# Cross attention: attention weights transposed by half tiles of 64 rows into two banks, output projection moved behind the context product

## The edit

The weights of a batch are turned in one go, directly behind its successor's scores: every 128x128 piece as two transposes of 64 rows x 128 columns, the upper 64 rows of both units into bank 0, the lower into bank 1. ScalarE copies bank 0, VectorE bank 1, each when all 16 are done. The keys of the next batch are turned behind the weights, from step 2 on, and so ScalarE's high half stands behind the exponentials of unit 0, and VectorE's low half behind its copy of the weights. The projection and the turn of the normed rows stand behind the context product on TensorE; VectorE's and ScalarE's own work for these keeps its place.

```diff
@@ -503,7 +503,8 @@
 
         turn_ps, context_ps = ps("turn_ps", [P, 512]), ps("context_ps", [P, 512])
         score_ps = ps("score_ps", [P, NJ, 2, 512])
-        weight_ps = [ps(f"weight_ps{n}", [P, 512]) for n in range(NJ)]
+        weight_ps = [ps(f"weight_ps{r}", [P, 512]) for r in range(2)]
+        HROWS = P // 2
         project_ps = turn_ps[:, 0:D]
         inverse_ps = context_ps[:, NJ * P:2 * NJ * P].rearrange("p (j q) -> p j q", j=NJ)
 
@@ -531,6 +532,9 @@
         def turn_at(b):
 
             return normal_at(b - 1)
+
+        def turned_half(b, r):
+            return weights_t[b % 2][:, :, :, :, r * HROWS:(r + 1) * HROWS].rearrange("p e c j q -> p (e c) j q")
 
         everything = 16 * (2 + len(EXPERT_SMALL) + len(EXPERT_SPREAD))
 
@@ -570,12 +574,18 @@
                                          start=term == 0, stop=term == 2, skip_group_check=True)
                 last.then_inc(s["scored"], 1)
 
-            def turn_weights(u):
-                pe.wait_ge(s["weighed"], u + 1)
-                until(pe, s[f"weights_t{u % NJ}_ready"], u // NJ)
-                for e in range(2):
-                    for c in range(LC):
-                        last = pe.transpose(weight_ps[u % NJ][:, (e * LC + c) * P:(e * LC + c + 1) * P], weights[u % NW][:, e, c * P:(c + 1) * P], ident[:, :])
+            def turn_weights(b):
+
+                pe.wait_ge(s["weighed"], NJ * (b + 1))
+                until(pe, s["weights_t0_ready"], b)
+                until(pe, s["weights_t1_ready"], b)
+                for j in range(NJ):
+                    for e in range(2):
+                        for c in range(LC):
+                            to = ((j * 2 + e) * LC + c) * HROWS
+                            for r in range(2):
+                                half = slice(r * HROWS, (r + 1) * HROWS)
+                                last = pe.transpose(weight_ps[r][:, to:to + HROWS], weights[(NJ * b + j) % NW][half, e, c * P:(c + 1) * P], ident[half, half])
                 last.then_inc(s["weights_turned"], 1)
 
             def turn_keys(b):
@@ -587,6 +597,21 @@
                     pe.transpose(turn_ps[:, c * P:(c + 1) * P], keys[:, b, c, :, :].rearrange("p e d -> p (e d)"), ident[:, :])
                 pe.matmul(turn_ps[:, LC * P:LT], last_key[:, b, :, :].rearrange("p e d -> p (e d)"), ident[:, 0:2],
                           start=True, stop=True).then_inc(s["keys_turned"], 1)
+
+            def project(i, b):
+                pe.wait_ge(s["context_ready"], BT * (i + 1))
+                pe.wait_ge(s["keys_low_ready"], min(b + 2, B))
+                for a in range(NP):
+                    last = pe.matmul(project_ps, context[i % 2][:, a, :, :].rearrange("p b s -> p (b s)"), omap[:, a, :], start=a == 0, stop=a == NP - 1,
+                                     skip_group_check=True)
+                last.then_inc(s["projected"], 1)
+
+            def turn_rows(i, b):
+                pe.wait_ge(s["rows_ready"], i + 1)
+                pe.wait_ge(s["keys_low_ready"], min(b + 2, B))
+                for c in range(DC):
+                    last = pe.transpose(project_ps[:, c * P:(c + 1) * P], rows[:, c * P:(c + 1) * P], ident[:, :])
+                last.then_inc(s["rows_turned"], 1)
 
             first.tensor(pe)
             first.turns_free(pe)
@@ -599,27 +624,12 @@
                     turn_keys(1)
                 if batch(b) is not None:
                     score(NJ * b + 1)
-                if b > 0 and batch(b + 1) is not None:
+                if b == 1:
+                    turn_keys(2)
+                if batch(b - 1) is not None:
+                    turn_weights(b - 1)
+                if b > 1 and batch(b + 1) is not None:
                     turn_keys(b + 1)
-                if batch(b - 1) is not None:
-                    turn_weights(NJ * (b - 1))
-                if batch(b - 1) is not None:
-                    turn_weights(NJ * (b - 1) + 1)
-                if project_at(b) is not None:
-                    i = project_at(b)
-                    pe.wait_ge(s["context_ready"], BT * (i + 1))
-                    pe.wait_ge(s["keys_low_ready"], min(b + 2, B))
-                    for a in range(NP):
-                        last = pe.matmul(project_ps, context[i % 2][:, a, :, :].rearrange("p b s -> p (b s)"), omap[:, a, :], start=a == 0, stop=a == NP - 1,
-                                         skip_group_check=True)
-                    last.then_inc(s["projected"], 1)
-                if turn_at(b) is not None:
-                    i = turn_at(b)
-                    pe.wait_ge(s["rows_ready"], i + 1)
-                    pe.wait_ge(s["keys_low_ready"], min(b + 2, B))
-                    for c in range(DC):
-                        last = pe.transpose(project_ps[:, c * P:(c + 1) * P], rows[:, c * P:(c + 1) * P], ident[:, :])
-                    last.then_inc(s["rows_turned"], 1)
                 if batch(b - 2) is not None:
                     done = b - 2
 
@@ -641,13 +651,17 @@
                                              weights_t[done % 2][:, e, c, :, :].rearrange("p j r -> p (j r)"), start=False, stop=c == LC - 1,
                                              skip_group_check=True)
                     last.then_inc(s["summed"], 1)
+                if project_at(b) is not None:
+                    project(project_at(b), b)
+                if turn_at(b) is not None:
+                    turn_rows(turn_at(b), b)
 
         def scalar(act):
             def weigh(u):
                 b, j = divmod(u, NJ)
                 act.wait_ge(s["peak_ready"], u + 1)
 
-                until(act, s["weights_turned"], u - NW + 1)
+                until(act, s["weights_turned"], b - NW // NJ + 1)
                 until(act, s["left_over_ready"], u - NW + 1)
                 until(act, s["inverted"], u - NS + 1)
                 for e in range(2):
@@ -670,14 +684,16 @@
                     done = b - 3
                     act.wait_ge(s["summed"], done + 1)
                     act.activation(inverse_sb[:, :, :], inverse_ps, ACT.Copy).then_inc(s["inverse_copied"], 1)
-                if batch(b + 1) is not None:
+                if b < 2:
                     high_keys(b + 1)
                 if batch(b) is not None:
                     weigh(NJ * b)
+                if b > 1 and batch(b + 1) is not None:
+                    high_keys(b + 1)
                 if batch(b - 1) is not None:
-                    act.wait_ge(s["weights_turned"], NJ * (b - 1) + 1)
+                    act.wait_ge(s["weights_turned"], b)
                     until(act, s["summed"], b - 2)
-                    act.activation(weights_t[(b - 1) % 2][:, :, :, 0, :], weight_ps[0][:, :].rearrange("p (e c q) -> p e c q", e=2, c=LC), ACT.Copy).then_inc(s["weights_t0_ready"], 1)
+                    act.activation(turned_half(b - 1, 0), weight_ps[0][:, :].rearrange("p (j m q) -> p m j q", j=NJ, q=HROWS), ACT.Copy).then_inc(s["weights_t0_ready"], 1)
                 if batch(b) is not None:
                     weigh(NJ * b + 1)
                 if turn_at(b) is not None:
@@ -773,12 +789,14 @@
                     low_keys(1)
                 if batch(b) is not None:
                     find_peak(NJ * b + 1)
-                if b > 0 and batch(b + 1) is not None:
+                if b == 1:
+                    low_keys(2)
+                if batch(b - 1) is not None:
+                    dve.wait_ge(s["weights_turned"], b)
+                    until(dve, s["summed"], b - 2)
+                    dve.tensor_copy(turned_half(b - 1, 1), weight_ps[1][:, :].rearrange("p (j m q) -> p m j q", j=NJ, q=HROWS)).then_inc(s["weights_t1_ready"], 1)
+                if b > 1 and batch(b + 1) is not None:
                     low_keys(b + 1)
-                if batch(b - 1) is not None:
-                    dve.wait_ge(s["weights_turned"], NJ * b)
-                    until(dve, s["summed"], b - 2)
-                    dve.tensor_copy(weights_t[(b - 1) % 2][:, :, :, 1, :], weight_ps[1][:, :].rearrange("p (e c q) -> p e c q", e=2, c=LC)).then_inc(s["weights_t1_ready"], 1)
                 if batch(b) is not None:
                     invert(NJ * b)
                     invert(NJ * b + 1)
```

## The program it belongs to

```python
q_r = einsum('bshq,hqr->bhsr', rope(q_big), W_qr)
k_r = einsum('bld,hdr->bhlr', kv_r, W_kr)          # kv_r: rotated context, 257 rows of 64
attn = softmax(einsum('bhsr,bhlr->bhsl', q_r, k_r), axis=-1)
ctx_c = einsum('bhsl,bld->bhsd', attn, kv_r)        # the context product
ctx_lat = einsum('bhsd,hkd->bhsk', ctx_c, w_kc_kv)
x = x + ctx_lat.transpose(0, 2, 1, 3).reshape(B, S, H * K) @ Wo.T
```

## Where the time went without the edit

| | before |
|---|---|
| median of 3 runs | 400.73 us (399.5 to 421.09) |
| profiled execution, its own time | 399.96 us |
| span of the slowest core (core 2) | 397.8 us |
| busy: PE, DVE, ACT, POOL | 371.7, 265.5, 214.3, 193.9 us |
| 120 to 140 us: PE, DVE, ACT busy in 20 us | 18.80, 12.99, 12.47 us |
| granted clock, 108 to 175 us | 1.00 |
| the eight cores' spans | 395.5 to 397.8 us |

### One profiled run, no edit

One profiled execution on the slowest core, in us unless ns is written; L12 is line 12 of the kernel. 1 busy time (PEld: TensorE's weight loads), 2 busy tenths in 40 slices (PEclk: granted clock), 3 DMA queues, 4 the chain that ended last, 5 costly groups with the idle time before them and its releaser, 6 DMA issues.

```text
span 397.8 us, 8869 instructions; the slowest of 8 cores (395.5 to 397.8 us)
## 1 busy us (share of the span) xinstructions
PE 371.7 (93%) x3158; PEld 292.0 (73%) x3158; DVE 265.5 (67%) x596; ACT 214.3 (54%) x597; POOL 193.9 (49%) x260
## 2 busy tenths in 40 slices
PE   6799999997999999987989999999999998899996
PEld 5565444545777676755878999999999987788995
DVE  3266767795566757543567777777777777867564
ACT  1354434465574747441466665566666664566662
POOL 1058797971265756410176474447544466553000
PEclk9899999998699999999999999999999999999999
DMA  6947110007700000001400060013002100000000
GB/s 183 327 137 263 41 43 0 0 2 239 273 1 2 2 1 2 2 0 54 185 2 2 2 239 2 2 49 147 2 2 92 51 2 2 2 1 2 1 28 26
DMA packets 6586, 23.98 MB, mean 60 GB/s; under 512 B 2192, under 2 KB 3984, under 8 KB 5520
## 3 DMA queue, kind: packets, MB, share of 16 engines
q1 hardware_dynamic: 5744, 23.03, 17.1%
q10 hardware_dynamic: 800, 0.39, 0.4%
HBM read 22.89 MB, written 0.52 MB: 59 GB/s over the span
## 4 chain that ended last, share of the span: by engine, by line
PE 45%; DVE 3%; ACT 3%; issue 2%; POOL 1%; ACTq 0%; DVEq 0%; POOLq 0%
PE s_pair_ps L1222 5%; PE s_vg_ps L72 3%; PE s_vg_ps L71 3%; PE s_vg_ps L73 3%; PE s_head_ps L1108 3%; PE s_s_ps L71 2%; PE s_out_ps L71 2%; PE s_out_ps L1094 2%; PE s_out_ps L72 2%; PE s_out_ps L73 2%; PE s_qk_ps L1154 2%; PE s_pair_ps L1117 2%; PE s_qk_ps L71 2%; PE s_qk_ps L73 2%; PE s_qk_ps L72 2%
## 5 line engine op out<-in xcount | busy, mean ns | idle before, releaser
L1722 DVE RECIPROCAL s_inv_z<-s_s_ps 128x256 f32<-128x256 f32 x16 | 28.1, 1756 | 16.2 <-PE s_s_ps L1306 16.2
L1021 POOL TENSOR_TENSOR s_prob_z<-s_prob,s_inv_z 128x256 f32<-128x256 f32 x16 | 11.8, 738 | 49.2 <-ACT s_prob L1435 49.2
L1041 POOL TENSOR_TENSOR group_low<-staging,group_high 128x512 fp32r<-128x512 f32 (+1 forms) x18 | 32.8, 1838 | 3.0 <-ACT group_high L1459 3.0
L654 ACT ACTIVATE a_weights<-a_score_ps,a_peak 128x257 f32<-128x257 f32 x64 | 30.0, 483 | 2.9 <-DVE a_peak L747 1.8
L349 PE MATMUL q_big_ps<-q_q_full,staging 128*96 128x512 f32 x64 | 30.2, 594 | 1.3 <-DVE q_straight L419 1.2
L419 DVE TENSOR_TENSOR q_straight<-q_big_ps,q_crossed 96x512 f32<-96x512 f32 x32 | 20.5, 680 | 15.4 <-POOL q_crossed L276 15.2
L702 POOL TENSOR_TENSOR a_left_over<-keys,a_weights 128x128 f32<-128x128 f32 x32 | 12.9, 404 | 36.1 <-ACT a_weights L654 36.0
L276 POOL TENSOR_TENSOR q_crossed<-q_crossed,sin_q 96x1024 f32<-96x1024 f32 x8 | 18.8, 2353 | 15.4 <-ACT q_crossed L246 15.4
L407 DVE TENSOR_TENSOR q_big_ps<-q_big_ps,cos_q 96x1024 f32<-96x1024 f32 x16 | 19.6, 1222 | 9.1 <-ACT q_crossed L246 9.0
L72 PE MATMUL s_vg_ps<-group_high,rows_low 128*128 128x512 f32 x64 | 25.2, 394 | 0.0
L71 PE MATMUL s_vg_ps<-group_low,rows_high 128*128 128x512 f32 x64 | 25.2, 394 | 0.0
(11 more groups left out here) (270 smaller groups left out, 1237.6 us busy)
## 6 DMA issues: line engine op xcount, KB each, us to landing
staging<-in_slot_w SPq DMA_DIRECT2D x4, 2304.0 KB, 11.4
staging<-in_wq SPq DMA_DIRECT2D x4, 512.0 KB, 6.9
fold_w<-in_xwo_t SPq DMA_DIRECT2D x1, 2048.0 KB, 7.8
staging<-in_ffn_a SPq DMA_DIRECT2D x1, 1856.0 KB, 10.1
staging<-in_wkq SPq DMA_DIRECT2D x4, 384.0 KB, 6.7
staging<-in_ffn_b SPq DMA_DIRECT2D x1, 1344.0 KB, 7.1
fold_w<-in_fold SPq DMA_DIRECT2D x1, 1024.0 KB, 10.9
staging<-in_ctx SPq DMA_DIRECT2D x2, 512.0 KB, 14.9
```

Source lines behind the costliest of these rows:

```text
L654: last = act.activation(weights[u % NW][:, e, 0:L], score_ps[:, j, e, 0:L], ACT.Exp, bias=peak[:, u % NS, e:e + 1], accum_out=total[:, u % ...
L1041: pool.tensor_tensor(low, part_of(staging[m % 2], part), high.bitcast(F32), ALU.subtract).then_inc(low_ready[part], 1)
L1722: dve.reciprocal(inv_z[u % 2][:, :], s_ps[:, 256:256 + GM]).then_inc(s["inv_z_ready"], 1)
```

## Timing with the edit

Slower: a run takes 1.1% more time than it did.

The changed kernel takes 404.93 us (median; 403.5 to 405.87), the kernel before 400.8 us. The ratio is 1.0107, 95% interval 1.0083 to 1.0131: by the ratio, 4.3 us slower. Forecast were 400.0 us and a range of 396.5 to 404.0.

A forecast was written before the change was run, and what follows sets the result against it. TensorE was taken to fill ordinary 4.00 us steps, a ScalarE and VectorE chain close behind. 0 to 1 us lost there, minus 1 in projection steps, minus 1 in stalls: about minus 1, 400.0 us, range 396.5 to 404.0.

The forecast's parts named there:

- Half transposes free 0.25 us of TensorE a batch: Cross attention batch steps: sixteen halves at 49 ns take 0.78 us, eight full transposes 1.07; about 0.25 us freed a batch.
- Little of it reaches the end: Ordinary cross attention steps: the ScalarE and VectorE chain holds them at 4.0 to 4.1 us, 0 to 1 us lost over ten.
- TensorE's stalls ahead of the transposes of the normed rows shrink by half: Before the row turn, TensorE waits 0.97 us for the keys' low half; two such stalls halve, minus 1 us.
- the steps with a projection give back another 1 us: Four steps with a projection, where TensorE has much to do: its 0.25 us each come back, minus 1 us.
- Sum: about minus 1 us: Whole kernel: ordinary steps, projection steps and row turn stalls together give about minus 1 us, so 400.0 us.
- the forecast's way to a slower kernel: Half transposes at 95 ns: sixteen take 1.52 us, 0.45 more in 16 batches, 408 us; slower by over 2%, chance 0.05.
- the rival: Theory 2, set up for the experiments: the new order's chain and waits cost the time at full clock; no chance given.

## Review

### Why the prediction was wrong

Forecast were 400.0 us, measured 404.93, 4.3 us more than before by the ratio. The main cause is TensorE's clock in the drain of the cross attention, from its last scores to the next stage. In the traced execution two of the eight cores ran 10.2 and 13.7 us of it at 1.2 GHz; in every timed run one to three cores had as low a mean clock, and the slowest core is the time. On the slowest core two context products took 1.98 us each where a core at full clock took 1.08, and the last projection 6.52 us, not 3.72. With 32 idle transposes put into TensorE's waits in the drain, the clock stayed at 1.00 and the kernel took 1.0034 times the one before, not 1.0107: 2.9 of the 4.3 us came back.

- **Half transposes free 0.25 us of TensorE a batch: right, and more.** Sixteen take 0.69 us with their tail, eight whole ones 1.07: 0.38 us, or 0.31 from start to the start of what follows. The Trainium skill, page "TensorE: Matmul & The Clock Gate", section "Why this matters for your kernels", says that matmuls of small K placed in distinct row groups run concurrently, with starts at most 4 ns apart. The trace agrees in part: 64 columns start about 40 ns apart where 128 take about 115, faster per column, but not at once.
- **Little of it reaches the end, since a chain of ScalarE and VectorE takes over at 4.0 to 4.1 us: right.** An ordinary step went from 4.00 to 4.07 us, inverse copy to inverse copy on ScalarE is the same 4.07, and TensorE waits 0.41 us in it.
- **TensorE's stalls ahead of the transposes of the normed rows shrink by half, 1 us gained, and the steps with a projection give back another 1 us: the stall did (0.97 to 0.48 us), the gain between projections did not come.** A new wait of 0.70 us stands ahead of the scores that follow a projection. Four batches take 20.88 us, 20.84 before. From the first scores to the last, with the clock full in both by filling, the new order is 0.74 us ahead (72.86 against 73.60): close to the 1 us forecast for the steps, but none of it lies between projections.
- **"Sum: about minus 1 us": the step that failed.** Its terms add up to minus 1 to minus 2 us, all of them from the steps; the drain behind them was left out, as if it stayed the same. At full clock it grew from 15.7 to 17.2 us: the projection now ends behind the context product, VectorE takes its sum ahead of the next maxima, and these begin 1.67 us behind the scores where it was 0.87. In the kernel before with the projection and the row transposes alone moved, the drain was 17.2 us too, and the kernel 1.3 us slower (1.0032).
- **The clock had no term.** The table of the kernel before shows 1.00 from 108 to 175 us, and the forecast took that as given while it took work away from TensorE and moved waits together: the last weights, turned in one go, now wait 1.39 us. It was the larger part of the loss. Even the forecast's way to a slower kernel, half transposes at 95 ns and 408 us, looked for the loss in TensorE's work; they ran at 40 ns.

Against the rival, that the new order costs all of it at full clock: this is true of the smaller part. With idle transposes in TensorE's waits at the head of the stage in both orders, and in the drain of the new one, the new order is 0.43% slower, 1.7 us; 0.74 us of it is seen in the traces of a core, and the rest is open.

What is shown and what is argued: that waits in the drain cost the clock is shown by filling them, though the changed kernel with and without filling were not run side by side; each stands by its ratio to the kernel before. That it takes the half transposes as well is argued, by elimination: the kernel before, with the projection moved and the last weights turned together, had the same 1.39 us wait and whole transposes, and no core had a mean clock below 0.983 in six runs (1.0029). The halves alone in the old order were not run. With the projection put back ahead of the context product the drain kept its clock, but the kernel took 1.0179 times the one before, since the keys' low half is then waited for up to 1.98 us and the clock is lost in the steps.

### What to carry to other kernels

A change of order inside a pipelined loop has to be costed in its drain too, where no next batch hides a wait: follow each engine's fixed order from the last scores to the next stage. If TensorE gets less to do and its waits are moved together, read the granted clock core by core, because one core out of eight at 1.2 GHz is the time. Filling such a wait with idle transposes is quick to try, and here it took 2.9 us off. The fastest kernel measured here is the old order with its head filled (0.9953).

### What the runs showed of the hardware

- Transposes can hold TensorE at 2.4 GHz. With nothing but identity transposes added in the waits, the granted clock was 1.00 through a drain in which it had fallen to 0.50. The Trainium skill, page "TensorE: Matmul & The Clock Gate", section "Part 4: PE-mode transpose", says that they do not count as busy in the same way and that the full clock does not engage for them. The measurement here differs and decides: between other matmuls they held the full clock. Whether transposes alone would raise it, no run here shows.
- The same 20 transposes at the head made the kernel before faster by 0.47% (0.9953), though they do nothing else: all eight cores of its trace kept the clock through the stage, in which those of the kernel before had lost it for 3.4 to 10.2 us each.
- The same program loses the clock on some cores and not on others: in one execution cores 0 and 2 ran 10.2 and 13.7 us of their drain at 1.2 GHz and core 1, with the same waits of 1.38 and 1.26 us, did not.
- Transposes of 64 rows on alternating row halves start about 40 ns apart (sixteen in 0.62 us), whole ones about 115 (eight in 0.93 us).
